# Value biases of the second attention layer: added in SBUF by GpSimd instead of by one-row matmuls into PSUM

## What was changed

`bvo1` now holds the three folded bias rows repeated over all 128 partitions. The one-row products are gone, and GpSimd adds the biases to the copied values in SBUF: for the windows and the compressed values after half of the rounds of the choice (`biased`), and for the chosen tokens after their copy. TensorE waits for these additions before it uses the values.

```diff
-        bvo1 = sb("bvo1", [1, 3 * DIM])
+        bvo1 = sb("bvo1", [P, 3, DIM])
...
+            def biased(g, bb):
+
+                pool.wait_ge(proj_done, PIECES * g + 8 * bb + 6)
+                nc.gpsimd.tensor_tensor(vw[:, bb], vw[:, bb], under(bvo1[0:WIN_KEYS, 2, :], TILES_PER_BATCH), ALU.add).then_inc(values_biased, 1)
+                pool.wait_ge(proj_done, PIECES * g + 8 * (bb + 1))
+                nc.gpsimd.tensor_tensor(vc[:, bb], vc[:, bb], under(bvo1[:, 0, :], CT), ALU.add).then_inc(values_biased, 1)
...
-                tiles(*ATTENTION1)
+                half = ROUNDS // GB
+                for bb in range(GB):
+                    tiles(*ATTENTION1[half * bb:half * (bb + 1)])
+                    biased(g, bb)
+                rest = ATTENTION1[ROUNDS:]
+                at = rest.index("sel") + 1
+                tiles(*rest[:at])
+                pool.wait_ge(sel_done, 4 * g + 2)
+                nc.gpsimd.tensor_tensor(vs, vs, bvo1[:, 1, :], ALU.add).then_inc(chosen_biased, 1)
+                tiles(*rest[at:])
...
-                nc.tensor.matmul(PS[0:1, 0, 0:3 * DIM], par("bv"), par("wo"), start=True, stop=True).then_inc(folds_ready[1], 1)
+                nc.tensor.matmul(bank(0, 0, 3 * DIM), par("bv").to_broadcast([P, P]), par("wo"), start=True, stop=True).then_inc(folds_ready[1], 1)
...
-                            nc.tensor.matmul(o, xb[:, a:a + WIN_KEYS], wvo1[:, 2, :], start=True, stop=False)
-                            mm = nc.tensor.matmul(o, ones[0:1, 0:WIN_KEYS], bvo1[:, 2 * DIM:3 * DIM], start=False, stop=True)
+                            mm = nc.tensor.matmul(o, xb[:, a:a + WIN_KEYS], wvo1[:, 2, :], start=True, stop=True)
...
-                            o = bank(3, c * DIM, (c + 1) * DIM)
-                            nc.tensor.matmul(o, compT[:, bb, c * P:(c + 1) * P], wvo1[:, 0, :], start=True, stop=False)
-                            mm = nc.tensor.matmul(o, ones[0:1, :], bvo1[:, 0:DIM], start=False, stop=True)
+                            mm = nc.tensor.matmul(bank(3, c * DIM, (c + 1) * DIM), compT[:, bb, c * P:(c + 1) * P], wvo1[:, 0, :],
+                                                  start=True, stop=True)
...
                 def results(bb):
                     pe.wait_ge(bsT_done, 2 * (GB * g + bb + 1))
+                    pe.wait_ge(values_biased, 2 * (GB * g + bb + 1))
...
-                    nc.tensor.matmul(bank(3, 3 * n_sel, 3 * n_sel + DIM), selT, wvo1[:, 1, :], start=True, stop=False)
-                    nc.tensor.matmul(bank(3, 3 * n_sel, 3 * n_sel + DIM), ones[0:1, :], bvo1[:, DIM:2 * DIM], start=False, stop=True).then_inc(sel_ready, 1)
+                    nc.tensor.matmul(bank(3, 3 * n_sel, 3 * n_sel + DIM), selT, wvo1[:, 1, :], start=True, stop=True).then_inc(sel_ready, 1)
...
                 def chosen_results():
                     pe.wait_ge(sel_done, 4 * g + 4)
+                    pe.wait_ge(chosen_biased, g + 1)
...
-                    copy(bvo1[:], PS[0:1, 0, 0:3 * DIM]).then_inc(folds_done[1], 1)
+                    copy(bvo1[:], bank(0, 0, 3 * DIM)).then_inc(folds_done[1], 1)
```

More of the change, by code:

```diff
@@ L418, in two_layers @@
             sem(n) for n in ("sel_ready", "sel_done", "sel_max_ready", "sel_normed", "sel_added"))
+        values_biased, chosen_biased = sem("values_biased"), sem("chosen_biased")
         out_stored = sem("out_stored")
```

## The program it belongs to

```python
def _attend(x, Wq, bq, Wk, bk, Wv, bv):
    q = x @ Wq + bq
    k = x @ Wk + bk
    v = x @ Wv + bv
    s = jnp.einsum('...qd,...kd->...qk', q, k) * SCALE
    p = jax.nn.softmax(s, axis=-1)
    return jnp.einsum('...qk,...kd->...qd', p, v)
...
comp_out = _adjust(_attend(compressed, Wq, bq, Wk, bk, Wv, bv), L)   # 256 blocks of 4 tokens
sel_out = _adjust(_attend(selected, Wq, bq, Wk, bk, Wv, bv), L)      # the 64 best tokens
win_out = _adjust(win_ctx.reshape(B, -1, H), L)                      # windows of 32, step 16
combined = jnp.concatenate([comp_out * gates[..., 0:1], sel_out * gates[..., 1:2], win_out * gates[..., 2:3]], axis=-1)
out = combined @ Wo + bo
```

## Where the time went without the edit

| | before |
|---|---|
| median of 3 runs | 1009.13 us (1008.31 to 1010.62) |
| span of the profiled execution | 1005.4 us |
| TensorE matmul busy | 867.9 us (86%) |
| TensorE weight load busy | 615.4 us (61%) |
| VectorE busy | 589.4 us (59%) |
| ScalarE busy | 384.9 us (38%) |
| GpSimd busy | 390.7 us (39%) |
| share of TensorE in the chain that ended last | 68% |
| share of VectorE in that chain | 18% |

### Its profile

One profiled execution on the slowest core, in us unless ns is written; L12 is line 12 of the kernel. 1 busy time (PEld: TensorE's weight loads), 2 busy tenths in 40 slices (PEclk: granted clock), 3 DMA queues, 4 the chain that ended last, 5 costly groups with the idle time before them and its releaser, 6 DMA issues.

```text
span 1005.4 us, 15632 instructions
## 1 busy us (share of the span) xinstructions
PE 867.9 (86%) x4750; PEld 615.4 (61%) x4751; DVE 589.4 (59%) x1637; ACT 384.9 (38%) x959; POOL 390.7 (39%) x396
## 2 busy tenths in 40 slices
PE   5999977898997998799898773899899899999990
PEld 3666656765775677566576452556776566666660
DVE  5457648654555664665646768756568666733333
ACT  2324422224453443452434542333345444333331
POOL 2020210123344563560433843512237554566642
PEclk9999989999998999896899997687999999999996
DMA  9100010000002121300000135400001211611114
GB/s 347 45 1 1 1 42 1 11 3 25 22 26 71 35 48 42 86 25 6 24 22 27 37 69 184 175 8 16 19 22 41 66 41 35 163 40 42 42 32 132
DMA packets 45459, 52.14 MB, mean 52 GB/s; under 512 B 5968, under 2 KB 39120, under 8 KB 44496
## 3 DMA queue, kind: packets, MB, share of 16 engines
q1 hardware_dynamic: 35408, 30.80, 9.5%
q0 software_dynamic: 9984, 20.47, 7.7%
HBM read 34.73 MB, written 16.52 MB: 51 GB/s over the span
## 4 chain that ended last, share of the span: by engine, by line
PE 68%; DVE 18%; ACT 4%; DMA 4%; issue 4%; POOL 2%; SPq 0%; DVEq 0%; POOLq 0%
PE PS L719 18%; PE PS L713 9%; PE PS L817 5%; PE PS L841 5%; PE PS L754 5%; PE PS L830 3%; PE PS L788 3%; PE PS L854 3%; PE PS L889 2%; DVE act_g L1393 2%; DMA tile_x<-rows,token_at 2%; PE PS L973 2%; PE PS L898 1%; PE PS L962 1%; PE PS L706 1%
## 5 line engine op out<-in xcount | busy, mean ns | idle before, releaser
L719 PE MATMUL PS<-expert_mem,tile_xT 128*128 x624 | 281.7, 553 | 17.2 <-DVE act_g L1393 14.6
L598 POOL DMA_INDIRECT home<-tile_y,home_at x156 | 156.5, 1003 | 322.0 <-ACT tile_y L1128 267.6
L578 POOL DMA_INDIRECT tile_x<-rows,token_at x156 | 155.4, 996 | 136.1 <-DVE home_at L1567 58.6
L713 PE MATMUL PS<-expert_mem,hidT 128*128 x1092 | 154.0, 281 | 6.0 <-issue 3.7
L713 PEld LDWEIGHTS PS<-expert_mem,hidT 128*128 128x128 f32 x1092 | 136.0, 194 | 12.8 <-issue 9.0
L719 PEld LDWEIGHTS PS<-expert_mem,tile_xT 128*128 128x128 f32 x624 | 102.2, 197 | 67.7 <-issue 65.6
L1393 DVE SCALAR_TENSOR_TENSOR act_g<-act_g,PS 128x352 f32<-128x352 f32 (+1 forms) x117 | 66.9, 572 | 118.3 <-ACT act_g L1143 117.9
L1128 ACT ACTIVATE hidT<-PS 128x256 f32<-128x256 f32 (+1 forms) x234 | 89.0, 415 | 94.9 <-PE PS L754 94.9
L754 PEld LDWEIGHTS PS<-con_sb,hid 128*128 128x128 f32 x546 | 67.1, 141 | 69.5 <-issue 63.6
L1143 ACT ACTIVATE act_g<-PS 128x352 f32<-128x352 f32 (+1 forms) x117 | 59.3, 507 | 118.7 <-PE PS L719 118.5
L754 PE MATMUL PS<-con_sb,hid 128*128 128x128 f32 x546 | 87.5, 278 | 1.6 <-DVE hid L1396 0.9
(11 more groups left out here) (245 smaller groups left out, 1220.6 us busy)
## 6 DMA issues: line engine op xcount, KB each, us to landing
rows<-routed SPq DMA_DIRECT2D x4, 1024.0 KB, 5.3
normedT<-home SPq DMA_DIRECT2D x16, 256.0 KB, 3.7
routed<-home SPq DMA_DIRECT2D x16, 256.0 KB, 5.5
tile_x<-rows,token_at POOLq DMA_INDIRECT x156, 2.6
home<-tile_y,home_at POOLq DMA_INDIRECT x156, 2.3
X<-in_x SPq DMA_DIRECT2D x4, 512.0 KB, 7.8
expert_mem<-in_wg SPq DMA_DIRECT2D x1, 2048.0 KB, 10.0
expert_mem<-in_wu SPq DMA_DIRECT2D x1, 2048.0 KB, 13.9
```

The source lines that it names most:

```text
L578: pool.indirect_dma_start(tile_x[:, t % X_BUFS, :], None, rows[l][g], bass.IndirectOffsetOnAxis(ap=token_at[:, n % 2, t:t + 1], axis=0)).t ...
L598: pool.indirect_dma_start(home[l][g], bass.IndirectOffsetOnAxis(ap=home_at[:, n % 2, t:t + 1], axis=0), tile_y[:, t % Y_BUFS, :], None).th ...
L713: mm = nc.tensor.matmul(bank(tile_banks(alone, t % 2)[3], DIM, 2 * DIM), hidT[0:size, t % 2, j * P:(j + 1) * P], w_down[l][0:size, bass.ds ...
L719: nc.tensor.matmul(bank(tile_banks(alone, c % 2)[m], 0, ffn), tile_xT[:, c % 2, :], w[l][:, bass.ds(e, 1), :].rearrange("p o n -> p (o n)" ...
```

## Expected

The prediction took TensorE to bound the kernel in the projections of the second layer's attention. Its terms summed to 40 us, 35 after what VectorE takes back, so from 1009 us it forecast 974 us, range 962 to 989.

## Measured

Run time went down by 3.1%.

The changed kernel takes 978.13 us (median of 4 runs, 976.85 to 979.88), the kernel before beside it 1009.84 us (1008.31 to 1010.62). The ratio is 0.9694, with a 95% interval from 0.9674 to 0.9714: 31.7 us faster by the medians.

A forecast was written before the change was run, and what follows sets the result against it.

The forecast's parts named there:

- Four windows blocks: Value products of the second layer's attention projections: without one-row bias products each block saves 5.8 us, some 22 for four.
- the removed products' own time alone: Case in which only the one-row products' own time goes, some 21 us, and the clock still falls: 988 us.
- Compressed and chosen values: Bias products removed from these values in the projections: compressed pieces give about 1.8 us each, 7 in all, chosen 0.8.
- The clock: TensorE's clock falls in each of the four windows blocks should go, shortening the products that stay by about 10 us.
- What VectorE takes back: VectorE's choice chain takes back 2 to 3 us in the first group, and perhaps as much in the second.
- The sum of the gross gains: Windows blocks, compressed and chosen values and clock together on TensorE: 40 us, before what VectorE takes back.
- GpSimd's additions: About 12 us of bias additions on GpSimd, charged nothing since it was idle and the results are needed much later.
- The strongest way to slower: TensorE's gain spent entirely waiting for VectorE, each addition delaying expert-tile gathers by its length: 1021 us; slower had chance 0.03.

## Afterwards

### Why the prediction was right in direction and range, and which term it mis-sized

**The main cause.** The bias products were of one row, between products of 128 rows. Every change between the two forms stalled TensorE, and the clock fell in each block. With all 42 products kept but made 128 rows high, the kernel took 977.1 us, the changed one 978.1 and the one before 1009.8: the gain comes from losing the one-row form, not from having fewer products or from GpSimd. With the one-row columns kept but gathered into one wide product for each PSUM bank, so that far fewer changes of form were left, it took 986.4 us. The weight loads of TensorE before show the stall (start us, us, engine, line, what, idle time ahead):

```profile
450.75 0.21 PEld L973 LDWEIGHTS PS<-bvo,con_sb 1*80 1x80 f32 x2 [0.16 <-issue]
451.13 0.22 PEld L972 LDWEIGHTS PS<-wvo,normedT 128*80 128x80 f32 x2 [0.16 <-issue]
451.50 0.21 PEld L973 LDWEIGHTS PS<-bvo,con_sb 1*80 1x80 f32 x2 [0.16 <-issue]
```

and after the change the sixteen loads of a block run on without one:

```profile
451.92 1.79 PEld L989 LDWEIGHTS PS<-wvo,normedT 128*80 128x80 f32 x16
```

The Trainium skill, in "TensorEngine Tiling (Array Packing)", Key Properties, says that changing the tiling mode of the array drains the engine. No run here shows whether a one-row product changes that mode; a drain at each change of height would fit the traces, with 0.37 us per product beside a one-row one and 0.22 among products of one height, both at full clock.

**Four windows blocks, predicted to save 22 us.** By the chain of waits they took 7.69, 6.40, 7.43 and 7.70 us, and take 1.75, 1.79, 1.75 and 1.75 after: 22.2 saved. The reading that the neighbours of the removed products would shrink too was what made this right; the removed products' own time alone was put at some 21 us for the whole change. Part of the 22.2 us is the clock's: at full clock, with 0.37 us per product, a block of before would have taken 6.0 us, so about 5 us of the 29.2 that the four took came from the lower clock.

**Compressed and chosen values, predicted 7 and 0.8.** Measured 7.5 (2.59, 2.59, 1.47 and 2.60 us to 0.44 each) and 0.8.

**The clock, predicted to give 10 us on the products that stay.** Measured 10.4, by adding up the products of those stretches, such as the four of L977 that took 2.00 us in three places and take 0.86. With the other terms that is 40.9 us, against the 40 of the forecast. The falls in the blocks went, as forecast: the later part of each of the four blocks ran at 0.50 before, in stretches such as this one, with TensorE busy all through by its records.

```profile
453.80:463.00 9.20, 9.20 (x28) 5.82 (x28) 8.96 (x12) 1.76 (x5) 0.00 (x0) 0.50 0.03 7
```

The Trainium skill, in "TensorE: Matmul & The Clock Gate", Part 1, says that the gate lets the full clock through by how busy the array has been. The busy time of the records does not show this here: it is 9.20 of 9.20 us at the lower clock, and with the same products at full height it was 19.00 of 19.00 us at the full one. Whether the stalls or the one-row work itself lowers the clock stays open. With the one-row products gathered, three of four blocks kept the full clock, and in the first block of the second group it fell.

**What VectorE takes back, predicted 2 to 3 us and perhaps as much in the second group, 5 in all.** This is the term that was mis-sized: it took back some 9 us (40.9 gross, 31.7 net). The sum of the gross gains was right: with half of the choice's rounds left out, so that VectorE holds TensorE less, the change was worth 38.3 us (1008.6 to 970.3), and with all of them 31.7.

In the first group TensorE's waits for VectorE grew by 2.6 us (from 1.6 to 1.6, 1.6 and 1.0), the size that was forecast, but only 1.6 us of it in the way forecast. The wait of 1.0 came of GpSimd's additions, which slowed the last two operations of the choice; with the additions left out it was gone. In the second group TensorE waited 3.65 us where it had not waited at all, and the clock fell in that wait, so that the following expert step and the rest up to 674.1 us took 2.7 us more: 6.4 us together. VectorE's timeline of that place:

```profile
660.59 1.22 DVE L1765 MAX8 top<-attention_mem 2x8 f32<-2x1024 f32 x1
...
663.15 1.78 DVE L1768 TENSOR_TENSOR attention_mem<-attention_mem 2x1024 f32<-2x1024 f32 x1
664.96 2.28 DVE L1769 TENSOR_TENSOR_SCAN attention_mem<-attention_mem 2x1024 f32<-2x1024 f32 x1
667.27 0.69 DVE L1409 SCALAR_TENSOR_TENSOR act_g<-act_g,PS 128x512 f32<-128x512 f32 x1
```

What was missed is that in the second group the rounds are spread between the expert steps, and that two rounds and two closing operations stand in front of one of the last steps. From its second windows block to the end of the expert step behind it TensorE needed 17.9 us before and 6.4 after. That is 11.5 us less, while VectorE had only 6.7 us of idle time there before the change; most of the rest became TensorE's wait.

**GpSimd's additions, charged with nothing.** They took some 16 us of GpSimd instead of the estimated 12 (its busy time rose from 390.7 to 406.9). One of the four large ones ran 3.56 us in place of 2.35, and the small one behind it 1.70 in place of 0.73. TensorE waited for none of them, but they held VectorE's choice, by 1.3 us in the first group and 0.6 in the second. With the additions left out the first group's stage was 1.1 us shorter, the second's was level, and the kernel took 978.3 us (971.3 to 982.1). So the charge of nothing was right for the total to within the spread of the runs, and a cost of 1 us is not ruled out.

**The strongest way to slower** (TensorE's gain lost to VectorE and each addition delaying the gathers, 1021 us) had its first half, for some 9 of 41 us. Its second did not come: the kernel without the additions was no faster beyond the spread of its runs.

### What to carry to other kernels

A product of one row between products of full height cost far more here than its columns: look at the start-to-start time of its neighbours and at the granted clock of the stretch, not at its share of busy time. It need not leave TensorE; giving it the height of its neighbours, or gathering it into one wide product per bank, brought all (977.1 us) or about three quarters (986.4) of the gain here. Before summing what a faster TensorE saves, walk the other engine's program up to each point where TensorE waits for it, in every group on its own, since the interleaving differs.

### What was not expected of the hardware

Kept at full height, the 42 products cost nothing measurable (977.1 us, against 978.1 without them), and 7.3 us only once VectorE's choice was cut (977.6 against 970.3 us).

Some of VectorE's operations with two inputs from SBUF ran longer beside a GpSimd addition: the one of L1771 took 2.20 us, against 1.31 before, and the one of L1768 1.78 against 1.21. Beside the scan of L1769, which kept its 2.28 us, it was GpSimd's own addition that took longer, 3.56 us against 2.35. The rounds' operations beside another addition kept their 1.22 and 1.20 us.

```profile
475.01 2.20 DVE L1771 SCALAR_TENSOR_TENSOR attention_mem<-attention_mem,con_sb 2x1024 f32<-2x1024 f32 x1
477.24 1.10 DVE L1772 TENSOR_SCALAR attention_mem<-attention_mem 2x1024 f32<-2x1024 f32 x1
```

The Trainium skill, in "GPSIMD Engine Reference", Specifications, says that GpSimd shares its SBUF interfaces with VectorE and contends with its instructions in a two-port mode or with two SBUF inputs. The trace agrees for L1771 and L1768, with two inputs. L1772, with one, was slower as well (1.10 us against 0.73 before); no run shows in which mode it ran.
